# Reordering four pieces of work in the slots of a fused linear-attention kernel

**Profile.** One profiled execution on the slowest core, in us unless ns is written; L12 is line 12 of the kernel. 1 busy time (PEld: TensorE's weight loads), 2 busy tenths in 40 slices (PEclk: granted clock), 3 DMA queues, 4 the chain that ended last, 5 costly groups with the idle time before them and its releaser, 6 DMA issues.

```text
span 4768.3 us, 130151 instructions
## 1 busy us (share of the span) xinstructions
PE 4150.8 (87%) x55424; PEld 3253.3 (68%) x55488; DVE 3535.7 (74%) x8266; ACT 2201.5 (46%) x5962; POOL 1085.7 (23%) x973
## 2 busy tenths in 40 slices
PE   1999999999899999999999999999998999998576
PEld 1777777777777777777777777777777777776443
DVE  4777787777777777777777877777777777776587
ACT  2554445444544454444444544444444444443254
POOL 1222222222222222222222222222222222222110
PEclk9999999999999999999999999999999999999788
DMA  3000000000000000000000000000000000000132
GB/s 111 6 15 15 11 15 11 15 13 13 15 15 13 13 15 11 15 11 15 15 13 12 15 11 15 11 15 15 15 11 15 11 15 11 15 11 19 49 133 106
DMA packets 54689, 104.94 MB, mean 22 GB/s; under 512 B 10720, under 2 KB 10720, under 8 KB 53600
## 3 DMA queue, kind: packets, MB, share of 16 engines
q1 hardware_dynamic: 54112, 96.61, 6.0%
HBM read 63.04 MB, written 33.55 MB: 20 GB/s over the span
## 4 chain that ended last, share of the span: by engine, by line
PE 61%; DVE 21%; ACT 11%; issue 6%; DMA 1%; POOL 0%; SPq 0%; DVEq 0%; ACTq 0%; POOLq 0%
PE bank L558 22%; PE bank L608 13%; PE bank L696 9%; DVE S L1155 5%; DVE cv L1013 4%; PE bank L596 3%; PE bank L639 3%; PE bank L666 2%; PE bank L652 2%; ACT cv L795 2%; PE bank L503 1%; DVE tc L1138 1%; DVE o L1163 1%; DVE zg L930 1%; ACT raw L790 1%
## 5 line engine op out<-in xcount | busy, mean ns | idle before, releaser
L558 PE MATMUL bank<-xnh,wq 128*128 128x256 f16 x12288 | 1547.2, 278 | 2.9 <-DVE zg L930 2.5
L1013 DVE SCALAR_TENSOR_TENSOR cv<-raw,cw,cv 128x256 f32<-128x256 f32 x2304 | 1105.9, 540 | 534.6 <-ACT border L798 533.0
L558 PEld LDWEIGHTS bank<-xnh,wq 128*128 128x128 f16 x12288 | 1150.1, 99 | 223.6 <-issue 49.0
L1427 POOL TENSOR_TENSOR lc<-at,cst 128x512 f32<-128x512 f32 x320 | 440.6, 1382 | 611.0 <-DVE at L1106 356.7
L1448 POOL TENSOR_TENSOR orr<-ov,half_neg 128x4 f32<-128x4 f32 x128 | 130.2, 1017 | 1712.4 <-DVE ov L1184 1712.4
L839 ACT ACTIVATE pc<-bank 128x512 f32<-128x512 f32 x320 | 193.7, 605 | 697.4 <-PE bank L608 696.8
L696 PE MATMUL bank<-wo,hT 128*128 128x512 f32 x1024 | 457.3, 600 | 3.7 <-DVE hT L1196 3.7
L608 PEld LDWEIGHTS bank<-tc,lc 64*64 64x64 f32 x10240 | 333.6, 137 | 146.9 <-issue 140.9
L608 PE MATMUL bank<-tc,lc 64*64 64x64 f32 x10240 | 375.6, 224 | 38.7 <-issue 28.9
L608 PE MATMUL bank<-pc,uc 64*64 64x64 f32 x8192 | 294.0, 221 | 110.5 <-issue 104.3
L608 PEld LDWEIGHTS bank<-pc,uc 64*64 64x64 f32 x8192 | 260.6, 134 | 172.7 <-issue 152.2
(11 more groups left out here) (170 smaller groups left out, 6544.7 us busy)
## 6 DMA issues: line engine op xcount, KB each, us to landing
xin<-in_L_attn_x SPq DMA_DIRECT2D x64, 256.0 KB, 2.6
xs<-in_L_attn_x SPq DMA_DIRECT2D x64, 256.0 KB, 2.6
x_after_attention<-xs SPq DMA_DIRECT2D x64, 256.0 KB, 2.0
wq<-x_after_attention SPq DMA_DIRECT2D x10, 1024.0 KB, 5.7
out<-wq SPq DMA_DIRECT2D x10, 1024.0 KB, 4.3
wq<-in_L_attn_W_qkvz SPq DMA_DIRECT2D x4, 2048.0 KB, 28.3
qk<-x_after_attention SPq DMA_DIRECT2D x6, 1024.0 KB, 5.7
out<-qk SPq DMA_DIRECT2D x6, 1024.0 KB, 4.3
```

Of the source, the lines that this page charges most:

```text
L558: mm = pe.matmul(bank_of(name, t)[:, j * B * P:(j + 1) * B * P], wqh[:, k, h, wi, sel * D:(sel + 1) * D], xnh[:, xi, k, :, :], start=(k == ...
L1013: dve.scalar_tensor_tensor(out=acc, in0=inp, scalar=cw[:, f + j, tap:tap + 1], in1=acc, op0=ALU.mult, op1=ALU.add).then_inc(s["conv_step"], 1)
L1427: pool.tensor_tensor(lc[:, lev % 2], at[:, :, :], level_mask(lev), ALU.mult).then_inc(s["L_ready"], 1)
```

**Old kernel.**

| What | Value |
|---|---|
| Median time | 4758.67 us (4757.43 to 4758.68, 3 runs) |
| Profiled execution | 4770.05 us, span 4768.3 us |
| TensorE matmul busy | 4150.8 us (87%) |
| VectorE busy | 3535.7 us (74%) |
| ScalarE busy | 2201.5 us (46%) |
| GpSimd busy | 1085.7 us (23%) |
| Chain that ended last | TensorE 61%, VectorE 21%, ScalarE 11%, issue 6% |

**Reference program.**

```python
x = x + layernorm(attn(layernorm(x)))
x = x + layernorm(ffn(layernorm(x)))       # ternary weights

def attn(x):
    q, k, v, z = split(x @ W_qkvz)         # per head, 128 each
    b_, a_ = split(x @ W_ba)
    q, k, v = silu(causal_conv4(q, k, v))  # depthwise, 4 taps
    beta, g = sigmoid(b_), -exp(A_log) * softplus(a_ + dt_bias)
    # per chunk: T = inverse(I + strict_lower(beta k k' * decay))
    # v_n = T v_beta - (T k_beta exp(g)) S
    # out = (q exp(g)) S + tril(q k' * decay) v_n
    # S   = S exp(g_last) + (k exp(g_last - g))' v_n
    return (norm_weight * rmsnorm(out) * silu(z)) @ W_out
```

**Patch.** On TensorE a `yield` moves into the loop over the batches, so the transposes of the second batch fall one slot later, and the gate matmuls share a slot with the first half projection. The `yield` after each gate matrix goes, so that matrix shares a slot with the half projection behind it, and part 1 has two slots fewer. On VectorE the statistics of the next x move from piece 7 to piece 5 of part 1, and two of the slots between the first chunk and the second move behind the second chunk's subtraction that uses S.

```diff
 @block.tensor: front(t, part)
                         fill(name, t, mm)
-                    yield
+                        yield
 
                     for b in range(B):
                         drained(pe, f"xT{b}", t)
...
                     fill("gates", t, mm)
-                    yield
...
                     if part == 1 and i in (1, 3):
                         matrix(i // 2)
-                        yield
 @block.vector: front(t, part)
+                    if i == 5 and part == 1 and t + 1 < TILES:
+                        x_statistics(t + 1)
                     if i == 7:
-                        if part == 1 and t + 1 < TILES:
-                            x_statistics(t + 1)
                         lengths(t, part)
 @block.vector: main(n, t, b, other, last)
                     empty(f"kS{c}", n, op)
                     if c == 1:
                         next(norm0)
+                        for _ in range(2 if b == 0 else 2):
+                            more()
                     more()
                     more()
...
                     if c == 0:
                         next(norm0)
-                        for _ in range(3):
+                        for _ in range(1):
                             more()
```

**Estimate beforehand.** It took TensorE to bound the stretch, busy for 87% of the span. Terms of 1.4 + 1.3 + 1.2 + 1.3 - 0.5 + 0.8 - 0.5 = 5.0 us a pair gave 160 us, 100 kept: 4659 us, between 4600 and 4735.

**Effect.** New time over old: 0.9503, so faster.

The kernel takes 4522.45 us (4519.04 to 4527.40, 4 runs) where the kernel before takes 4758.68 us on the same chip: a ratio of 0.9503, 95% interval 0.9486 to 0.9519.

A forecast was written before the change was run, and what follows sets the result against it.

The forecast's parts named there:

- ScalarE's copies come too early: ScalarE's v2 and v3 copies precede TensorE's projections; two slots fewer gain 1.2 and 1.3 us a pair on two TensorE waits.
- a gate matrix alone in a slot leaves TensorE idle: In the odd tile TensorE idles 2.17 us; sharing the slot with a projection half covers 1.3 us of it.
- the second x transposes wait for a bank: VectorE's last z product frees the bank; one slot later removes 1.9 us a pair, 0.5 given back, 1.4 gained.
- the discount: Some of each closed gap reopens where VectorE is next in line, so 100 us of 160 us is kept.
- give-backs: Losses within the terms: 0.5 us as gates follow the transposes closely, 0.5 an unfilled slot, 0.5 a delayed state update.
- VectorE's term: Fewer convolutions before the second chunk's subtraction take 0.8 of w1's 1.1 us a pair; earlier x statistics cost 0.5 us.
- The charge: The earlier x statistics delay the first chunk's state update a little, 0.5 us a pair.
- The unfilled slot at the second chunk: The price of two slots fewer on TensorE, near the second chunk: 0.5 us a pair.

**Why the prediction was wrong in size and right in direction.**

**The cause.** No arithmetic was saved: TensorE's 55,424 matmuls are the same, and its idle time fell by 180.4 us and its busy time by 65.4 us of a span that shrank by 245.8 us. It stood still because ScalarE and VectorE, each in its own fixed order, had a piece in front that was not ready or not urgent. The largest piece was ScalarE's: its copies of v2 and v3 stood one slot ahead of TensorE's projections of them, so it idled 4.86 and 4.12 us and delayed the copies that TensorE needed; these waits of TensorE fell from 111.4 to 9.0 us. The change does this by having TensorE project earlier, with two slots fewer ahead of them. It can be done from the other side: with TensorE's slots of before, and ScalarE's pieces one slot later on top of VectorE's new order (the x statistics earlier, two slots behind the subtraction), the same two waits fell to the same 9.0 us, and the kernel went from 4687.75 us with VectorE's new order alone to 4585.79 us. The Trainium skill says in "Perfetto Trace Analysis", section "Tensor Engine Instruction (MATMUL, LD_WEIGHTS)", that ScalarE and VectorE are "strict FIFO". The trace agrees: in the kernel before, what stood behind such a piece on ScalarE waited with it, 4.86 us in the longer case.

**Right: which waits go.** The prediction said that ScalarE's copies come too early, that a gate matrix alone in a slot leaves TensorE idle, and that the second x transposes wait for a bank. These waits went, and the idle time fell by 180.4 us where its terms added up to 160 us. That the two are close is partly luck: the closed gaps came to 230 us where it had counted 182, and what came back in waits on VectorE was 58 us where it had counted, after VectorE's own gain, 22. The second x transposes were put at 1.4 us a pair, 45 us; moved alone they took 39.3 us off the idle time, and the kernel from 4761.66 to 4711.42 us.

**Wrong: the discount.** The prediction kept only 100 of its 160 us because gaps would reopen where VectorE is next in line. The largest of these waits does grow, if VectorE's order stays: with only the gate matrix sharing its slot, the wait of w1, the second chunk's product that needs VectorE's subtraction, grew from 36.3 to 154.8 us and the kernel stopped at 4690.20 us. But VectorE's parts are there to meet that. With the whole change w1 waits 43.3 us. The prediction took 60 us off for a wait that another part of the same change removes, and for give-backs that its terms already held. Without the discount its sum gives 4599 us, still above the measured 4522.45 us.

**Wrong: VectorE's term.** It was sized at 0.8 - 0.5 = 0.3 us a pair, 10 us in all: 0.8 us off the w1 wait in the trace before, 0.5 us charged to the earlier x statistics. Alone VectorE's parts took the kernel to 4687.75 us, 74 us below before: w1's wait fell by 32.6 us, 1.0 a pair, and 38.9 us is busy time. The charge was not seen: TensorE's waits for the updated state were 14.4 us before and 14.1 us with these parts. Left where they were, the statistics stood in front of the subtraction: 2.1 us of the 4.09 us that w1 waited with only the gate matrix sharing its slot. And the parts work together: moved one by one, the x transposes and gates, the gate matrix, and VectorE's parts are worth 50 + 71 + 74 = 195 us against 236 together. By the profiles the surplus is idle time, 39.3 + 65.1 + 34.3 = 138.7 us one by one against 180.4 together: earlier matmuls need the earlier subtraction.

**Missing: the clock.** Every wait was priced at its own length, and the clock at nothing. In the trace before, behind a 1.95 us wait of the x transposes, the granted clock was 0.71 in the mean, and the scores took 3.63 us where they take 1.97 us at 1.00. Fourteen useless matmuls put into that wait in nearly every pair, with the wait's end unchanged, made the kernel 28 us faster, 4733.61 us against 4761.66. In the whole change 65.4 us is busy time of the same matmuls, as large as a whole part. But a wait has no fixed price in clock either: slow scores followed 22 of the 30 waits of 1.95 us before, and none of 30 with ScalarE's pieces one slot later on VectorE's new order, where 58.7 us of busy time went.

**Also off.** The unfilled slot at the second chunk was priced at 0.5 us; w1 waits 1.28 us there after the change, and 0.26 us before.

**What stays open.** The statistics were never moved alone, so their share is only argued from w1's waits of 4.09 us and of 2.18 us, measured in the whole change with VectorE's two slots put back. ScalarE's pieces were never moved without VectorE's new order. Of the 38.9 us of busy time that VectorE's parts alone take off, 16.6 us is in the projections and 7.8 us in the inversion; the projection behind the 2.17 us gap was slow in 3 of 31 pairs, before in 12. Why the clock falls behind one such gap and not behind another was not shown.

**What to carry to other kernels.**

Where engines run fixed orders of pieces, compare the slot in which one engine makes a piece with the slot in which the next one asks for it: an engine that asks one slot early holds up all behind it, and one slot on the consumer was worth 102 us here, about half of it idle time and half the clock. Judge a set of reorderings together: the wait that one part would reopen may be what another part removes, as here, 195 us apart and 236 us together. Price a wait of TensorE with the matmuls behind it, by their times at both clock levels in the trace, as a range: here the clock fell behind some waits of one length and not behind others.

**What the runs showed of the hardware that was not expected.**

In the kernel before, a wait of 1.95 us was followed by a stretch at a mean granted clock of 0.71, while with useless matmuls in 1.69 us of it the clock stayed at 1.00 and 32 matmuls took 1.97 instead of 3.63 us. Not every gap does this, and not the same gap every time. The 1.95 us wait was followed by slow scores in 22 of 30 pairs of the kernel before and in none of 30 where ScalarE's pieces were one slot later on VectorE's new order. Behind the 2.17 us gap at the gate matrix the next 12 matmuls took 2.74 us in one pair of the trace before and 1.48 us in another; they were slow in 12 of 31 pairs there, in 3 of 31 with VectorE's parts alone, and in 24 of 31 with the useless matmuls in the other wait.

Across the kernels the clock of the whole run did not follow idle time alone: with only the gate matrix sharing its slot TensorE was idle 552.4 us at a clock of 0.962, before 617.5 us at 0.964; with ScalarE's pieces one slot later it was idle 527.1 us at 0.985, with the whole change 437.1 us at 0.979.
